# Attention inside a macaron layer: a table of PSUM banks, diagonal blocks spread over the stream, and copies ahead of the exponential

### Which function is being tuned?

```python
x = x + 0.5 * ffn(layernorm(x))            # 8 experts, one per token, capacity 512
h = layernorm(x)                           # x is (2, 2048, 256)
q, k, v = heads(h @ Wq.T), *map(heads, split(h @ Wkv.T))
sim = where(causal_mask, -max, einsum('bhid,bhjd->bhij', q * dh ** -0.5, k))
m = max(sim, axis=-1, keepdims=True)
e = exp(sim - m)
out = einsum('bhij,bhjd->bhid', e, v) / (sum(e, axis=-1, keepdims=True) + eps)
x = x + merge(out) @ Wo.T
x = x + 0.5 * ffn(layernorm(x))
```

### What was edited?

- The diagonal pieces of the early list and of the late list are set into it at equal distances; before, each stood among the pieces of its own tile.
- A table chooses each job's bank: the one that is free first, if a job that ScalarE takes holds its bank for five jobs and one that VectorE reads for two. Before, banks followed in turn.
- In `spread`, a unit's weight is 24 plus its columns; before, 96 plus its columns.
- Both row transposes come three units after the unit of the last piece they need; before, two.
- ScalarE does the jobs of a half (copies, and row or window copies that stand there) ahead of that half's exponential; before, behind it.
- The wait for a quarter of Q and K stands at the first piece of each list order that needs it.

```diff
-def pieces(t):
-    w, a = divmod(t, BT)
-    full = [("full", t, h, c) for h in range(GH) for c in range(w)]
-    before = len(full) * 3 // 4
-    return full[:before] + [("diagonal", t)] + full[before:] + [("beside", t, j) for j in range(a)]
-EARLY = [p for t in range(EARLY_T) for p in pieces(t)]
-LATE = [p for t in range(EARLY_T, QT) for p in pieces(t)]
+def pieces(tiles, diagonals_from):
+    diagonals = [("diagonal", t) for t in tiles]
+    others = [p for t in tiles for w, a in [divmod(t, BT)] for p in
+              [("full", t, h, c) for h in range(GH) for c in range(w)] + [("beside", t, j) for j in range(a)]]
+    every = (len(others) - FOLD_LAG - 2 - diagonals_from) / len(diagonals)
+    out = list(others)
+    for k in reversed(range(len(diagonals))):
+        out.insert(diagonals_from + round(k * every), diagonals[k])
+    return out
+COPIES, FOLD_LAG = 4, 5
+EARLY = pieces(range(EARLY_T), 0)
+LATE = pieces(range(EARLY_T, QT), LAST_CHUNKS + 1)
+SCALAR_HOLD, VECTOR_HOLD = 5, 2
...
-    weight = [96 + c for c in columns]
+    weight = [24 + c for c in columns]
...
-        insert(SPLIT_LATE + 2, ("rows", False))
-        insert(SPLIT_EARLY + 2, ("rows", True))
+        insert(SPLIT_LATE + 3, ("rows", False))
+        insert(SPLIT_EARLY + 3, ("rows", True))
...
+        def banks(jobs_in_order):
+            free, chosen = [0] * RING, []
+            for at, job in enumerate(jobs_in_order):
+                r = min(range(RING), key=lambda r: (max(free[r], at), free[r]))
+                free[r] = at + (SCALAR_HOLD if is_taken(job) else VECTOR_HOLD)
+                chosen.append(r)
+            return chosen
+        BANKS = {k: banks(kinds(*k) + [("window", WINS - 1)]) for k in ((None, True), (0, True), (0, False))}
+        def bank_of(g, nxt, number):
+            return bank[banks_of(g, nxt)[number]]
...
                     for half in range(2):
+                        jobs_at(half)
                         act.wait_ge(scores_ready, per_group(g, 2 * NU, 2 * n + half + 1))
                         nc.scalar.activation(ex[n % ERING][:, 2 * half:2 * half + 2, off:WIN],
                                              score[half][:, :, off:WIN], ACT.Exp).then_inc(exp_done, 1)
-                        jobs_at(half)
```

More of the change, by code:

```diff
@@ L56 @@
 LAST_CHUNKS = 8
-def pieces(t):
-    w, a = divmod(t, BT)
-    full = [("full", t, h, c) for h in range(GH) for c in range(w)]
-    before = len(full) * 3 // 4
-    return full[:before] + [("diagonal", t)] + full[before:] + [("beside", t, j) for j in range(a)]
-EARLY = [p for t in range(EARLY_T) for p in pieces(t)]
-LATE = [p for t in range(EARLY_T, QT) for p in pieces(t)]
+def pieces(tiles, diagonals_from):
[10 more added lines that the diff above has]
+LATE = pieces(range(EARLY_T, QT), LAST_CHUNKS + 1)
 PIECE_PARTS = WINS - 1 + BT
 DIAGONAL_PART = PIECE_PARTS - 1
-COPIES, FOLD_LAG = 4, 5
+SCALAR_HOLD, VECTOR_HOLD = 5, 2
 CHUNKS = [(t, h, c, min(WIN, (t + 1) * P - c * WIN))
@@ L556, in piece_scores @@
     w, a = divmod(t, BT)
-    if piece in (EARLY[0], EARLY[10], EARLY[36], LATE[0]):
-        pe.wait_ge(m.quarter[s][w], visit * (16 * QDMAS))
+    for v in range(WINS):
+        if piece == next(p for p in EARLY + LATE if p[1] // BT >= v):
+            pe.wait_ge(m.quarter[s][v], visit * (16 * QDMAS))
     if kind == "full":
@@ L941, in taken_done, with banks_of, previous_use @@
             return n if g is None else g * TAKEN_A_GROUP + (TAKEN_BEFORE + n)
-        def previous_use(g, number):
-            if number >= RING:
-                return g, number - RING
+        def banks(jobs_in_order):
[6 more added lines that the diff above has]
+        BANKS = {k: banks(kinds(*k) + [("window", WINS - 1)]) for k in ((None, True), (0, True), (0, False))}
+        def banks_of(g, nxt):
+            return BANKS[None if g is None else 0, nxt]
+        def bank_of(g, nxt, number):
+            return bank[banks_of(g, nxt)[number]]
+        def previous_use(g, nxt, number):
+            r = banks_of(g, nxt)[number]
+            own = [m for m in range(number) if banks_of(g, nxt)[m] == r]
+            if own:
+                return g, nxt, own[-1]
             if g is None:
                 return None
-            if isinstance(g, int) and g == 0:
-                return None, max(m for m in range(BEFORE) if m % RING == number)
-            return g - 1, max(m for m in range(PER_GROUP) if m % RING == number)
+            at, jobs_there = (None, BEFORE) if first(g) else (g - 1, PER_GROUP)
+            return at, True, max(m for m in range(jobs_there) if banks_of(at, True)[m] == r)
         def groups(eng, body):
@@ L1080, in copy, with rows_out @@
                 act.wait_ge(job_ready, jobs_done(g, number + 1))
-                nc.scalar.activation(copies[:, n % COPIES, :], bank[number % RING][:, :], ACT.Copy).then_inc(taken, 1)
-            def rows_out(g, number, early):
+                nc.scalar.activation(copies[:, n % COPIES, :], bank_of(g, nxt, number)[:, :], ACT.Copy).then_inc(taken, 1)
+            def rows_out(g, nxt, number, early):
                 n = GH * (EARLY_T if early else QT - EARLY_T)
@@ L1088, in rows_out @@
                     act.wait_ge(rows_stored, per_group(g, 32, 32 if early else 16))
-                nc.scalar.activation(max_rows[0:n, :, :], bank[number % RING][0:n, 0:PARTS * P // 2].bitcast(BF16)
+                nc.scalar.activation(max_rows[0:n, :, :], bank_of(g, nxt, number)[0:n, 0:PARTS * P // 2].bitcast(BF16)
                                      .rearrange("r (c x) -> r c x", c=PARTS), ACT.Copy).then_inc(rows_ready, 1)
@@ L1092, in rows_out, with turn_out @@
                 act.sem_inc(taken, 1)
-            def turn_out(at, g, number, w):
+            def turn_out(at, g, nxt, number, w):
                 act.wait_ge(job_ready, jobs_done(at, number + 1))
@@ L1098, in turn_out @@
                     act.wait_ge(normalised, per_group(g, WINS, w))
-                nc.scalar.activation(turned[:, :], bank[number % RING][:, :], ACT.Copy).then_inc(taken, 1)
+                nc.scalar.activation(turned[:, :], bank_of(at, nxt, number)[:, :], ACT.Copy).then_inc(taken, 1)
             def null_job(number):
@@ L1126, in jobs_at @@
                             if what == "rows":
-                                rows_out(g, number, arg)
+                                rows_out(g, nxt, number, arg)
                             elif what != "window":
@@ L1130, in jobs_at @@
                             elif arg >= 0:
-                                turn_out(g, g, number, arg)
+                                turn_out(g, g, nxt, number, arg)
                             elif first(g):
@@ L1134, in jobs_at @@
                             else:
-                                turn_out(g, g - 1, number, WINS - 1)
+                                turn_out(g, g - 1, nxt, number, WINS - 1)
                     act.wait_ge(pv_done, raised(g, NU, n - ERING + 1))
                     for half in range(2):
+                        jobs_at(half)
                         act.wait_ge(scores_ready, per_group(g, 2 * NU, 2 * n + half + 1))
@@ L1153, in _ @@
                 if job[0] == "rows":
-                    rows_out(None, number, True)
+                    rows_out(None, True, number, True)
                 elif is_copied(job):
@@ L1157, in _, with piece @@
             groups(act, step)
-            turn_out(GROUPS - 1, GROUPS - 1, LAST, WINS - 1)
+            turn_out(GROUPS - 1, GROUPS - 1, False, LAST, WINS - 1)
         @block.vector
         def _(dve):
-            def piece(g, s, number, p):
+            def piece(g, nxt, s, number, p):
                 dve.wait_ge(job_ready, jobs_done(g, number + 1))
-                piece_maximum(nc, m, s, p, bank[number % RING][:, :]).then_inc(job_read, 1)
+                piece_maximum(nc, m, s, p, bank_of(g, nxt, number)[:, :]).then_inc(job_read, 1)
             def fold(g, nxt, s, number, p):
@@ L1219, in step @@
                         elif what == "own":
-                            piece(g, s, number, arg)
+                            piece(g, nxt, s, number, arg)
                         elif what == "next":
-                            piece(g, 1 - s, number, arg)
+                            piece(g, nxt, 1 - s, number, arg)
                     for k in range(len(unit), 5):
@@ L1231, in _ @@
                 if not is_taken(job):
-                    piece(None, 0, number, job[1])
+                    piece(None, True, 0, number, job[1])
             for number, job in enumerate(kinds(None, True)):
@@ L1240, in free @@
             def free(g, number, nxt=True):
-                use = previous_use(g, number)
+                use = previous_use(g, nxt, number)
                 if use is not None:
[L1244 to L1247, removed]
+                    at, full, n = use
+                    if is_taken(kinds(at, full)[n]):
+                        pe.wait_ge(taken, taken_done(at, full, n + 1))
                     else:
```

(8 more changed lines are left out.)

### What did one profiled run look like?

How to read it: one execution, slowest core, us unless ns; L and a number is a source line. 1 busy time by engine, 2 the same in 40 slices (tenths; PEclk the granted TensorE clock), 3 DMA queues, 4 the chain that set the end, 5 groups by cost and what they waited for, 6 DMA issues and landing times. The chain is left out here.

```text
span 1322.2 us, 42802 instructions
## 1 busy us (share of the span) xinstructions
PE 1074.0 (81%) x16856; PEld 608.9 (46%) x16856; DVE 892.7 (68%) x1796; ACT 716.3 (54%) x925; POOL 542.2 (41%) x661
## 2 busy tenths in 40 slices
PE   3737056887899999999899999899999999789280
PEld 3736033443344445444444444444444443579270
DVE  4715064788788888888788888788988950166150
ACT  1201011221587788788688788687788789522010
POOL 1648525422242443443343343253253242215486
PEclk9869567999799999999899999999999999885595
DMA  9756444443250120120120120020030000152564
GB/s 317 236 184 71 62 162 142 161 152 128 79 170 17 44 76 3 46 75 4 34 83 8 32 84 8 19 89 18 17 88 18 6 3 2 41 187 73 177 69 56
DMA packets 88335, 107.04 MB, mean 81 GB/s; under 512 B 23624, under 2 KB 77601, under 8 KB 87848
## 3 DMA queue, kind: packets, MB, share of 16 engines
q1 hardware_dynamic: 74752, 87.17, 20.4%
q0 software_dynamic: 12288, 16.22, 7.3%
q10 hardware_dynamic: 1088, 0.79, 0.2%
HBM read 53.94 MB, written 50.86 MB: 79 GB/s over the span
## 5 line engine op out<-in xcount | busy, mean ns | idle before, releaser
L1140 ACT ACTIVATE at_e<-at_s 128x1024 f32<-128x1024 f32 (+3 forms) x640 | 545.7, 902 | 138.5 <-PE at_s L1331 136.7
L580 DVE TENSOR_REDUCE pm<-at_b 128x1 f32<-128x512 f32 x712 | 455.5, 685 | 82.3 <-PE at_b L562 79.8
L1331 PE MATMUL at_s<-q,k 99*32 99x512 bf16 (+3 forms) x5120 | 356.7, 351 | 11.7 <-issue 6.9
L1287 PE MATMUL at_o<-at_e,v 128*32 128x512 f32 (+3 forms) x2560 | 299.3, 532 | 2.1 <-DVE pm L580 1.5
L562 PE MATMUL at_b<-k,q 96*32 96x512 bf16 x2848 | 272.3, 388 | 12.3 <-ACT at_copies L1081 5.8
L1331 PEld LDWEIGHTS at_s<-q,k 99*32 99x32 bf16 x5120 | 132.8, 97 | 131.0 <-ACT at_e L1140 41.8
L1051 POOL TENSOR_SCALAR_AFFINE_SELECT at_e<-at_e 128x256 f32<-128x256 f32 x256 | 102.0, 407 | 186.2 <-ACT at_e L1140 183.1
L1025 POOL TENSOR_SCALAR_AFFINE_SELECT at_copies<-at_copies 128x512 f32<-128x512 f32 x116 | 73.6, 635 | 216.3 <-ACT at_copies L1081 213.7
L562 PEld LDWEIGHTS at_b<-k,q 96*32 96x32 bf16 x2848 | 79.9, 96 | 150.2 <-DVE pm L580 63.9
L568 PEld LDWEIGHTS at_b<-k,q 96*32 96x32 bf16 x4640 | 91.5, 97 | 91.0 <-issue 35.0
L582 DVE TENSOR_REDUCE pm<-at_b 128x4 f32<-128x512 f32 x174 | 115.7, 687 | 20.1 <-PE at_b L568 19.1
(11 more groups left out here) (125 smaller groups left out, 1133.0 us busy)
## 6 DMA issues: line engine op xcount, KB each, us to landing
slots<-empty SPq DMA_DIRECT2D x16, 516.0 KB, 8.8
f_xe<-slots SPq DMA_DIRECT2D x16, 516.0 KB, 7.1
q_parts<-pr_parts SPq DMA_DIRECT2D x8, 768.0 KB, 5.1
k_parts<-pr_parts SPq DMA_DIRECT2D x8, 768.0 KB, 4.0
q<-q_parts SPq DMA_DIRECT2D x32, 192.0 KB
k<-k_parts SPq DMA_DIRECT2D x32, 192.0 KB
X<-x SPq DMA_DIRECT2D x4, 1024.0 KB, 9.7
sum<-X SPq DMA_DIRECT2D x1, 4096.0 KB, 14.5
```

The source lines that it names most:

```text
L580: return nc.vector.tensor_reduce(rows[:, h, c:c + 1], values, AX.X, ALU.max)
L1140: nc.scalar.activation(ex[n % ERING][:, 2 * half:2 * half + 2, off:WIN], score[half][:, :, off:WIN], ACT.Exp).then_inc(exp_done, 1)
L1287: last = pe.matmul(sums[32 * h:32 * h + 32, off:WIN], V[s][:, kb * GH + h, :], ex[n % ERING][:, h, off:WIN], start=(kb == 0), stop=(kb == ...
L1331: last = pe.matmul(score[half][k:k + COLS, h, off:WIN], K[s][:, kb // BT, hh, key:key + COLS], Q[s][:, w, hh, off:WIN], start=True, stop=True)
```

### How fast was the old version?

| | before |
|---|---|
| time, median of 3 | 1324.68 us |
| profiled execution, its own time | 1323.97 us |
| its span | 1322.2 us |
| TensorE busy | 1074.0 us (81%) |
| VectorE busy | 892.7 us (68%) |
| ScalarE busy | 716.3 us (54%) |
| GpSimd busy | 542.2 us (41%) |

### What was predicted before the run?

It took TensorE in the attention stage as the bound, 103.19 us of work in 107 us. Gains of 2.4 + 1.3 less 1.2 gave 2.5 us a group, 20 us in eight groups: 1324.7 to 1305 us, range 1285 to 1322 us.

### Did it help?

Slower: a run takes 2.6% more time than it did.

The changed kernel takes 1359.19 us (median of 4 runs, 1356.18 to 1360.76) against 1323.41 us for the kernel before (1321.01 to 1327.28). The ratio is 1.0265, with a 95% interval from 1.0233 to 1.0297: about 35 us more. The prediction was 1305 us, with a range from 1285 to 1322 us.

What follows compares the result with a forecast made beforehand.

Steps and rivals of the forecast that it cites:

- waits for reductions "stay or even grow": In the attention groups, TensorE's waits for VectorE's reductions, 57.2 us, would not shrink, as VectorE is near its limit.
- Half of TensorE's waits for ScalarE's copies of diagonal blocks gone, for 2.4 us a group: At the score banks, weight loads' waits for copies, 4.8 us a group, halve on the path; the other half is hidden.
- the three means that the prediction named: Copying ahead of the exponential, spreading the diagonals and giving a held bank a longer turn, together to save 2.4 us a group.
- The later row transposes, for 1.3 us a group: Row transposes one unit later find the split done, so about 1.3 us a group of TensorE's wait goes.
- The cost of the copies ahead of the exponential, up to 1.2 us a group: Copies placed ahead of 16 exponentials a group give back up to 1.2 us of the gain.
- The way to the other side: Late rows' store and reload land about 2.7 us later, adding some 2 us a group, for 1341 us; slower 0.12.

### Why was the prediction wrong?

**The main cause.** The kernel is 2.65% slower because of the bank table, which gives jobs read by ScalarE a longer turn on one of three banks. With the banks taken in turn again and all else changed, it took 1325.47 us, a ratio of 1.0022 to the kernel before; with the table alone in the kernel before, 1341.39 us, a ratio of 1.0142. Three banks are all there are, so what ScalarE's 22 jobs a group gain in distance, VectorE's lose: 47 of 139 bank uses come one or two jobs behind a VectorE job instead of three. TensorE's waits for reductions in front of the banks rose from 90.9 to 199.5 us in 660 us of the trace.

The Trainium skill's page "PSUM — Partial Sum Buffer" (Specifications (TRN2)) gives eight banks of 512 fp32 values per partition. This case's PSUM tiles fill them: two score tiles of two banks, one for the output, three for the pieces.

The Trainium skill's page "Perfetto Trace Analysis" (Matmuls) advises that independent matmul groups rotate through different banks, so that an evacuation overlaps the next matmuls. The trace agrees: where the table put a piece into the bank whose reduction was still running, TensorE stood idle for 0.38 us and VectorE then for 0.51 us. Both kernels use all three banks; in turn the time was 1325.47 us, by the table 1359.19 us.

**The step that failed: waits for reductions "stay or even grow".** The prediction let them grow but put nothing for it into its sum, with the reason that VectorE's work is the same and near its limit. The work is the same (893.1 us busy after, 892.7 us before), and with the banks in turn the waits for reductions were 87.5 us at 889.1 us of work, against 199.5 us with the table. What changed is how many jobs lie between a reduction and the next write to its bank. The prediction named the table only on the side of its gain. The term measured 1.024 in the changed kernel, some 32 us.

With reductions of 422 ns instead of 685 ns, over half of the columns, the table cost 0.5 to 0.8% instead of 2.4%. By these figures two thirds or more of its cost hang on the reductions' length; the rest is not settled.

**Half of TensorE's waits for ScalarE's copies of diagonal blocks gone, for 2.4 us a group.** As waits, all of them went: 39.2 us in front of the banks fell to none. This gain, too, did not come as time: with banks in turn and all else changed, these waits were 9.1 us, and that kernel (1.0022, 0.9997 to 1.0047) was no faster than the one before. Of the three means that the prediction named, spreading the diagonals did little: with the new order alone, 37.6 us of these waits stayed.

**The later row transposes, for 1.3 us a group.** The wait of their weight load fell only from 12.1 to 9.0 us in the changed kernel, where the matmul's wait for the split, 8.4 us, became one of 3.9 us for a reduction, as their bank, too, came two jobs behind VectorE. With banks in turn the load's wait was 2.4 us, so the gain came about there; it did not reach the end.

**The cost of the copies ahead of the exponential, up to 1.2 us a group.** As a wait this was larger. With banks in turn, TensorE's score loads waited 45.7 us for exponentials with the copies ahead and 13.9 us with the copies behind, which is about 5 us a group. As time no cost is left, as the copies' waits in front of the banks fell from 37.6 to 9.1 us by the same step. With the table, copies behind the exponential took 1353.6 us, a ratio of 1.0244 against 1.0265: no difference that the intervals tell. With banks in turn, copies ahead took 1325.47 us and copies behind 1329.73 us, a ratio of 1.003 that the overlapping intervals do not settle.

**The new order of the jobs, for which the sum had no term.** With only the places of the diagonals, the weights and the later row transposes changed, the kernel took 1329.73 us, a ratio of 1.0055 (1.0028 to 1.0082): a small cost, whose share among the three was not tried.

**The way to the other side.** The prediction let the kernel be slower through a late reload of the late rows. The changed kernel's list of waits has no such wait. With banks in turn it shows once, with 3.7 us, in 660 us of the trace. The kernel came out slower, but by another way: the reductions' waits, which that way held unchanged.

### What carries over to other kernels?

A ring of buffers has a fixed sum: with three banks the mean distance between two uses of one is three jobs, and a longer hold for one consumer is a shorter one for the others. Before trading it, count the uses at each distance and lay the distance beside the time of the consumer that loses: here the loser, VectorE, was busier (93.06 us of 107) than the winner, ScalarE (86.55 us). If a consumer holds its buffer too long, first try to take its work earlier: with the banks in turn, copying ahead of the exponential brought the waits for copies from 37.6 to 9.1 us, which spread diagonals alone had not done. Then look where the wait went, as the next section shows.

### What did the runs show that was not expected?

A wait can vanish from the profile without a gain: with banks in turn and all else changed, 30 us of copies' waits went, and as much came up at the exponentials (13.6 to 45.7 us), at 1.0022 of the time before. Both came with the copies ahead of the exponentials: with the copies behind them, the two waits were 37.6 and 13.9 us.

VectorE's time was not what the kernel ran at: with banks in turn and each reduction cut from 684 to 422 ns, the time moved only from 1.0022 to 0.9975 of that of the kernel before. The reductions' slope is (685 - 422) / 256 = 1.03 ns for each column. The Trainium skill's page "VectorE: DVE Perf Modes" (the perf-mode tier table) has a reduction in its 1x mode whatever its source, and the trace agrees: reductions from SBUF took 678 ns, those from PSUM 685 to 688 ns.
